# Image pieces for the projections requested by ScalarE instead of SyncE in an anisotropic frequency filter kernel

**Trace summary.** How to read it: one execution, slowest core, us unless ns; L and a number is a source line. 1 busy time by engine, 2 the same in 40 slices (tenths; PEclk the granted TensorE clock), 3 DMA queues, 4 the chain that set the end, 5 groups by cost and what they waited for, 6 DMA issues and landing times.

```text
span 1894.1 us, 35763 instructions
## 1 busy us (share of the span) xinstructions
PE 1742.9 (92%) x14658; PEld 1213.5 (64%) x14658; DVE 1043.9 (55%) x2204; ACT 591.4 (31%) x1017; POOL 751.8 (40%) x516
## 2 busy tenths in 40 slices
PE   4778999999999999998999989999999989999996
PEld 1356666666676666675666756667667667777774
DVE  0235774458545684447744468445774469545452
ACT  1333323333243333332332333333224232332221
POOL 0002344433344343443443424443344434455455
PEclk8979999999999999999999999999999999999998
DMA  9974788888898788888798778888798766788873
GB/s 365 366 282 178 254 307 327 300 284 289 308 322 301 281 287 304 325 274 286 270 322 322 282 241 332 316 317 291 257 329 304 271 222 229 245 291 298 272 240 134
DMA packets 149400, 540.90 MB, mean 286 GB/s; under 512 B 17383, under 2 KB 17646, under 8 KB 149239
## 3 DMA queue, kind: packets, MB, share of 16 engines
q1 hardware_dynamic: 112374, 404.39, 61.4%
q0 software_dynamic: 36864, 134.23, 18.3%
HBM read 404.34 MB, written 134.22 MB: 284 GB/s over the span
## 4 chain that ended last, share of the span: by engine, by line
PE 80%; DVE 11%; issue 3%; DMA 2%; SPq 2%; ACT 1%; POOL 1%; DVEq 0%; ACTq 0%; POOLq 0%
PE ps L457 45%; PE ps L486 7%; PE ps L507 6%; PE ps L474 6%; PE ps L417 5%; DVE zs L955 4%; PE ps L556 3%; DMA xn<-in_xn 1%; SPq L343 1%; PE ps L612 1%; PE ps L444 1%; DVE pc L871 1%; DVE pc L845 1%; PE ps L621 1%; SPq L369 1%
## 5 line engine op out<-in xcount | busy, mean ns | idle before, releaser
L395 POOL TENSOR_TENSOR res<-res,zs 128x1024 f32<-128x1024 f32 x256 | 605.1, 2364 | 1053.5 <-DVE zs L955 1050.7
L457 PE MATMUL ps<-wrt_sb,xc 128*128 128x256 f32 x4096 | 998.2, 391 | 0.0
L457 PEld LDWEIGHTS ps<-wrt_sb,xc 128*128 128x128 f32 x4096 | 755.2, 192 | 224.4 <-issue 123.2
L955 DVE SCALAR_TENSOR_TENSOR zs<-zs,wt,ps 128x256 f32<-128x256 f32 x1024 | 412.5, 477 | 433.6 <-PE ps L486 433.6
L659 ACT ACTIVATE zs<-ps 128x512 f32<-128x512 f32 x512 | 305.6, 597 | 762.1 <-PE ps L457 761.5
L968 DVE TENSOR_TENSOR res<-res,ps 128x512 f32<-128x512 f32 x512 | 317.2, 681 | 254.0 <-PE ps L507 173.7
L398 POOL DMA_DIRECT2D out<-res x256 | 146.4, 572 | 80.8 <-POOL res L395 70.4
L486 PE MATMUL ps<-dsb,expand_sb 8*128 8x256 f32 x2048 | 149.6, 406 | 29.8 <-issue 27.7
L507 PEld LDWEIGHTS ps<-comb_sb,turned 32*128 32x128 f32 x4096 | 127.4, 188 | 42.0 <-issue 30.0
L507 PE MATMUL ps<-comb_sb,turned 32*128 32x128 f32 x4096 | 152.0, 285 | 0.0
L474 PE MATMUL ps<-zs,kn 128*8 128x256 f32 x2048 | 135.4, 382 | 12.6 <-ACT zs L659 12.6
(11 more groups left out here) (122 smaller groups left out, 692.6 us busy)
## 6 DMA issues: line engine op xcount, KB each, us to landing
xc<-in_xc SPq DMA_DIRECT2D x256, 512.0 KB, 4.9
res<-in_xm SPq DMA_DIRECT2D x256, 512.0 KB, 4.7
out<-res POOLq DMA_DIRECT2D x256, 512.0 KB, 5.2
xn<-in_xn SPq DMA_DIRECT2D x224, 512.0 KB, 6.4
res<-in_xn SPq DMA_DIRECT2D x32, 512.0 KB, 13.3
comb_sb<-in_comb SPq DMA_DIRECT2D x1, 256.0 KB
wrt_sb<-in_wrt SPq DMA_DIRECT2D x1, 256.0 KB
wrg_sb<-in_wrg SPq DMA_DIRECT2D x1, 256.0 KB
```

Source lines behind the costliest of these rows:

```text
L395: nc.gpsimd.tensor_tensor(v, v, zs[:, t % ZS, :, :], ALU.add).then_inc(r_add, 1)
L457: last = mm(ps[:, pair, C * i:C * (i + 1)], xc[:, t % XS, h, P * n:P * (n + 1)], wrt_sb[:, h, :], start=(h == 0), stop=(h == CH - 1))
L955: stt(v, v, wt[:, b % 2, n:n + 1], ps[:, 2 + j, C * e:C * (e + 1)], ALU.mult, ALU.add).then_inc(y_set, 1)
```

**Timings so far.**

| what | us |
|---|---|
| median of three executions | 1898.06 (1888.38 to 1906.5) |
| profiled execution: its own time | 1895.88 |
| profiled execution: span | 1894.1 |
| TensorE busy | 1742.9 (92%) |
| VectorE busy | 1043.9 (55%) |
| GpSimd busy | 751.8 (40%) |
| ScalarE busy | 591.4 (31%) |
| TensorE's mean granted clock | 0.968 |
| DMA traffic | 540.90 MB, mean 286 GB/s |

**Computes.**

```python
# x: (8, 256, 128, 128) float32, wr: (256, 256)
xf = fftshift(fft2(x, norm='ortho'))
mag = abs(xf).mean(axis=1)
center = mag[:, h0:h0+7, w0:w0+7].reshape(B, 49)
params = relu(center @ w1 + b1) @ w2 + b2
kern = _aniso_kernels(params)                  # one 7x7 kernel per image
filt = depthwise_conv(concat([xf.real, xf.imag]), kern)
rr = einsum('bchw,oc->bohw', filt[:, :C], wr)  # ii likewise
out = ifft2(ifftshift(rr + 1j * ii), norm='ortho').real + x
```

**Change tried.**

`load_piece` becomes a function that takes the engine. SP still asks for the pieces of images 0 and 1. For images 2 to 7 (192 pieces of 512 KB) ScalarE (ACT) issues the DMA in the slot in which SP's program had it, after ACT's part of the parameter chain in that slot and before its copies of the projections. The sizes, the buffers, the semaphores and the waits of each request stay the same.

```diff
+        def load_piece(engine, b, g, i):
+            if i == 0 and place_before(b, g):
+                front_used(engine, *place_before(b, g))
+            at, c = front_place(b, g), 32 * g + 8 * i
+            engine.dma_start(places[at][:, i, :, :], xn_d[b, :, c:c + 8, :]).then_inc(xn_in[at], 16)
+
         @block_ctx.sync
         def _(sp):
-            def load_piece(b, g, i):
-                if i == 0 and place_before(b, g):
-                    front_used(sp, *place_before(b, g))
-                at, c = front_place(b, g), 32 * g + 8 * i
-                sp.dma_start(places[at][:, i, :, :], xn_d[b, :, c:c + 8, :]).then_inc(xn_in[at], 16)
-
             def load_front(b, g):
                 for i in range(4):
-                    load_piece(b, g, i)
+                    load_piece(sp, b, g, i)
...
             for t in range(TOTAL):
-                p, s = t // TILES, 2 * (t % TILES)
                 if t + XS < TOTAL:
                     load_mix(t + XS)
                 if RS <= t + 13 < TOTAL:
                     load_res(t + 13)
-                if p + 2 < NB:
-                    for at in (s, s + 1):
-                        if at in AT_LOAD:
-                            load_piece(p + 2, *AT_LOAD[at])
...
                 elif f < NB:
+                    if s in AT_LOAD:
+                        load_piece(act, f, *AT_LOAD[s])
                     if s in AT_RAW:
                         front_raw(f, AT_RAW[s])
                     if s in AT_TURN:
```

**Effect.** The edit saved 0.53% of the run time.

| | before | with the change |
|---|---|---|
| median | 1896.14 us (1888.38 to 1913.99, 20 runs) | 1887.99 us (1873.76 to 1896.51, 20 runs) |
| ratio | | 0.9947, 95% interval 0.9923 to 0.9971 |
| profiled execution: its own time | 1895.88 us | 1891.29 us |
| profiled execution: span | 1894.1 us | 1889.5 us |
| TensorE busy | 1742.9 us | 1741.7 us |

The kernel became 0.53% faster: clear of the noise, less than 1%. The work of the engines is the same; only waits and the clock can differ. These are the waits of the changed kernel, all engines, from 400 to 1894 us (us in total, times, longest); they answer to the earlier trace rows.

What follows compares the result with a forecast made beforehand. TensorE, 92% busy, was taken to bound the kernel where the change acts. 1898 + 4 (delayed ACT copies) - 0 (`res` loads) gave about 1901 us with a little for shared transfers, 8 times in 10 between 1882 and 1924.

Steps and rivals of the forecast that it cites:

- ScalarE has room for the requests: On ACT's queue: 192 requests of 0.434 us, 83 us, fall mostly into ACT's 655 us wait for the mixing matmuls.
- nine copies that a request might delay: Before the project matmuls: a 0.434 us request delays each of 9 ACT copies TensorE waits for, about 4 us more.
- The pieces ahead in SP's order are not what makes the `res` loads late: At VectorE's `res` loads: TensorE loses 1.7 us per 100 before L486 with or without pieces, so gain 0.
- The bound of 24.8 us for the faster side: TensorE's waits before L486: at most all 24.8 us go, 1873 us; chance of faster by over 1%: 0.12.
- The way to the slower side: Shared DMA engines: `res` tiles land in 6.1, not 4.7 us; 24 chunks, 34 us more, 1932 us; slower chance 0.19.

**Why the prediction was right and where it was wrong.**

The forecast was 1901 us and no change, with a range of 1882 to 1924 us; the time was 1887.99 us against 1896.14, a ratio of 0.9947. It lies in the range and within 1%, but on the side that the point did not name. A range of 42 us around a change taken for nothing would have held almost any small outcome; that the time fell into it says little for the reasoning.

**The main cause of the gain.** Once per image, in the 14th of its 16 units, VectorE waits for the `res` tile that completes a chunk of eight, and TensorE's next matmuls wait for VectorE. In the old order SP asked for a 512 KB piece of the projections' input just ahead of that tile. With the pieces on ScalarE the tile landed 9.9 us after VectorE began its work on the 13th unit, and not 11.3 (means of six images); TensorE's waits in that unit fell from 13.8 to 5.8 us over six images, and with the lower clock behind them those two units of six images took 149.9 us, not 164.0. That this place decides was shown with one piece alone: asked for one step later by SP, behind the tile, the old kernel took 0.9888 of its time (1878.14 us); with a second piece put ahead of the tile 1.0091 (1913.84 us); and the changed kernel with this one piece back on SP 0.999 (1897.57 us), its waits back at 14.7 us. The place also accounts for the size of the first two: its units took 21.6 us less and 24.7 us more than before in the traces, where the medians moved by 17.4 us less and 18.3 us more. For the change itself the size rests on less: the last of these runs and one pair of traces.

**ScalarE has room for the requests: right, and the cost was less than said.** The prediction gave 4 us for nine copies that a request might delay. TensorE's wait for those copies was 11.1 us before and 11.1 us after, so the term is 0; a request took 0.335 us on ScalarE against 0.434 on SP, and ScalarE still waits 653 us for TensorE's mixing matmuls.

**"The pieces ahead in SP's order are not what makes the `res` loads late": wrong, the step that failed.** It compared TensorE's wait per 100 us where pieces are asked for (18.1 us in 1094) with the rate where none are (6.7 in 400) and found 1.7 in both. Two things were wrong with it. The waits are not spread: where pieces are asked for, 6.1 of the 18.1 us are five waits of 1.2 us behind VectorE's own work in the 8th unit, which no load causes, and 12.0 us are five waits of 0.7 to 3.8 us in the 14th; a rate mixes the two, and the events had to be looked at one by one. And the last stretch is no control: without projections image 6 took 198.5 us, where images 0 to 5 took 223.1 to 230.5, so a tile has less time to arrive, and a wait there can come without any piece (2.2 us and 3.3 us in the old kernel). What the runs showed in its place: of these waits, the change took away 6.2 us from 400 to 1494 us, and one piece moved behind the tile took away 12.0 of the 13.8 us in the 14th unit of six images. The timeline of one such wait of the old kernel (the 9.83 us of VectorE that end at 793.98 us) shows the piece in the queue ahead of the tile; an average does not.

**The bound of 24.8 us for the faster side had the wrong price.** It counted only TensorE's standing, and all of it. No run gained more (17.4 us at most, by the medians), but part of the 24.8 us cannot go, and the part that can is worth more than its length. The three longest waits of the old kernel, 3.0 to 3.8 us, each drew a stretch at 1.2 GHz behind them: 3.82 us of waiting in image 2 were followed by 7 us with a mean granted clock of 0.56. In that image the two units took 30.2 us against 23.4 us where the changed kernel had no wait, 6.8 us for a wait of 3.8. The old kernel's three shorter waits there (0.7 to 1.7 us) drew none and cost about their length; in the changed kernel a wait of 1.7 us and one of 2.4 us did draw a short one and cost 3.5 and 4.1 us. So a microsecond of landing can be worth more than a microsecond: from the kernel with the piece behind the tile to the one with two ahead, the tile landed 5.0 us later (8.9 to 13.9) and the time rose by 35.7 us, over six images 6.0 us each.

**The way to the slower side was half right.** It said that pieces on their own queue share the DMA engines and make `res` tiles land later, and at the median they did: 5.6 us from request to landing, not 4.7. The Trainium skill, DMA: Bandwidth & Descriptors, section Issuing engines are not separate DMA queues, says that transfers started by different engines run interleaved on the same 16 DMA engines; these medians fit that. But it put that price on 24 chunks, of which the trace makes TensorE wait for a `res` tile in one of four, and there the piece taken out from ahead of the tile outweighed it. The sharing may be why the change gains less than the better order does; it is argued from two things. In the changed kernel a piece asked for by ScalarE 4.8 us ahead of the tile is still on its way when the tile is asked for, and the tile takes 6.2 us to land; with that one piece later on SP it takes 5.5 us. And with that piece alone on ScalarE it was asked for 8.8 us earlier, the store that frees the tile's buffer landed 1.5 us later, the tile landed at 11.5 us as in the old kernel, and the time was 0.9973 with an interval up to 1.0004.

**How far the gain holds.** On another chip, where the old kernel took 1881 us, its tile landed at 10.4 us and that of the changed kernel at 10.2 us, and the ratio was 1.001 (0.998 to 1.004). As far as these runs show, the gain of 0.5% belongs to conditions in which the old kernel's tile comes later. What makes it come later there is not shown; each landing is a mean of six images of a single trace, within one trace it varied by 1.6 to 5.7 us, and two traces of the old kernel from two chips differ by 0.9 us in the mean, so the 1.4 us between the old and the changed kernel would not stand alone. With the one piece behind the tile the gain there was 0.3% (ratio 0.997, 0.9938 to 1.0002), about a quarter of the first one. That the interplay of three pieces explains why one piece on ScalarE is not enough is shown for the landings only (9.7 us with three of them there, 11.4 us with two back on SP), not for the time.

**What to carry to other kernels.**

Where an in-order queue carries both urgent and patient loads, look at the one load that something waits for and at what stands right ahead of it in the queue; moving a single patient request behind it (1878 us) was worth more than moving 192 of them to another queue (1888 us, both against 1896 us). Here a second queue changed when the transfers started, and not what they share: the median landing of the `res` tiles went from 4.7 to 5.6 us. A request moved to an earlier time is not free either: with one piece asked for 8.8 us earlier, the store that frees the urgent load's buffer landed 1.5 us later. Do not average a wait over a stretch before you know how many events it has, and take as a control only a stretch whose pace is the same.

**What the runs showed of the hardware.**

A long wait of TensorE cost more than its length: three waits of 3.0 to 3.8 us lengthened their two units by 6.2 to 6.8 us each. In the 20 executions of the changed kernel the time follows the mean granted clock: 1873.76 us at 0.975 and 1895.93 us at 0.964. That is 22.2 us for 0.011; a difference of 0.011 in the mean is 2 x 0.011 x 1885 = 41 us at 1.2 instead of 2.4 GHz, of which half, 21 us, is lost by a TensorE that is busy throughout; the waits themselves are in the 22.2 us too. The Trainium skill, TensorE: Matmul & The Clock Gate, section Terms, gives the same rule, the throttled time times the share of the clock that is missing; the two executions agree with it to 1.5 us.

The same kernel took 1896 us on one chip and 1881 us on two others, a difference larger than the effect of the change. Only ratios taken on one chip could be compared.

The median time from request to landing is no measure for the load that matters: when it rose from 4.7 to 5.6 us, that of the awaited tile fell from 8.1 to 6.2 us (landed less asked in the table). On the third chip it fell from 7.4 to 7.1 us only.
